# Identity products on TensorE ahead of each joint softmax tile, in the shadow of its exponential

### What is the reference?

```python
def _L0_attn_ref(x, w_q, w_k, w_v, w_o, b_o):        # x: [8, 164, 192], 12 heads of 16
    q = jnp.einsum('bne,fe->bnf', x, w_q).reshape(B, H, N, D)
    k = jnp.einsum('bne,fe->bnf', x, w_k).reshape(B, H, N, D)
    v = jnp.einsum('bne,fe->bnf', x, w_v).reshape(B, H, N, D)
    dots = jnp.einsum('bhnd,bhmd->bhnm', q, k) / jnp.sqrt(jnp.float32(D))
    attn = jax.nn.softmax(dots, axis=-1)
    out = jnp.einsum('bhnm,bhmd->bhnd', attn, v)
    out = out.transpose(0, 2, 1, 3).reshape(B, N, E)
    return jnp.einsum('bne,fe->bnf', out, w_o) + b_o

h = jnp.concatenate([image_tokens, text_tokens], axis=1)
h = h + _L0_attn_ref(_layernorm(h), ...)
h = h + _L0_ffn_ref(_layernorm(h), ...)              # 192 -> 768, gelu, 768 -> 192
```

### What does the change do?

Ahead of the wait for a tile's exponential, PE now waits for the tile to be centred (from then on the bank's old scores are read by nobody) and multiplies the 82x82 corner of the identity by itself into the first 82 columns of the tile's bank, four times for tiles 0 to 3 and eight times for tiles 4 to 7. The tile's own transposes overwrite the result.

```diff
+STIR = 8
...
             def j_transpose_probs(b, i):
                 r = i % 4
+                pe.wait_ge(j_centred, nth(b, i))
+                for _ in range(STIR if i >= 4 else STIR // 2):
+                    t.transpose(bank[r][0:NH, 0:NH], ident[0:NH, 0:NH], ident[0:NH, 0:NH])
                 pe.wait_ge(j_prob_s, nth(b, i))
                 for l in range(JR):
                     for k in range(2):
```

### What does the profiler show before the change?

How to read it: one execution, slowest core, us unless ns; L and a number is a source line. 1 busy time by engine, 2 the same in 40 slices (tenths; PEclk the granted TensorE clock), 3 DMA queues, 4 the chain that set the end, 5 groups by cost and what they waited for, 6 DMA issues and landing times. The chain is left out here.

```text
span 693.0 us, 16415 instructions
## 1 busy us (share of the span) xinstructions
PE 606.6 (88%) x6324; PEld 518.4 (75%) x6324; DVE 407.9 (59%) x964; ACT 342.7 (49%) x621; POOL 175.4 (25%) x233
## 2 busy tenths in 40 slices
PE   0697999999999999999999998978789899889768
PEld 0476787788788778878878877867568788777657
DVE  4565576767767666676776757644465474554230
ACT  0235655754664575475466455252445545642511
POOL 3543342433434334243343333100001000000000
PEclk9989999999999999999999999995669899885688
DMA  7930010010110011020011000000000000000000
GB/s 142 238 57 1 1 15 13 0 32 28 45 17 9 9 51 34 11 26 0 9 51 45 0 1 2 3 2 2 1 1 4 1 16 4 1 16 1 1 15 15
DMA packets 35908, 15.99 MB, mean 23 GB/s; under 512 B 24959, under 2 KB 35029, under 8 KB 35866
## 3 DMA queue, kind: packets, MB, share of 16 engines
q1 hardware_dynamic: 35482, 14.59, 9.4%
q0 software_dynamic: 384, 0.79, 0.6%
HBM read 14.37 MB, written 1.01 MB: 22 GB/s over the span
## 5 line engine op out<-in xcount | busy, mean ns | idle before, releaser
L402 POOL TENSOR_TENSOR ps<-ps,mx 128x512 f32<-128x512 f32 x96 | 100.1, 1043 | 210.8 <-DVE mx L810 210.8
L807 DVE TENSOR_TENSOR ps<-banks_s,mask 128x512 f32<-128x512 f32 x96 | 65.4, 681 | 49.1 <-PE banks_s L1197 49.1
L1269 PE MATMUL banks_m<-h1T,w 97*128 97x256 f32 (+1 forms) x384 | 91.3, 379 | 0.8 <-DVE h1T L885 0.8
L533 ACT ACTIVATE pT<-banks_s 128x512 f32<-128x512 f32 x96 | 53.9, 596 | 70.3 <-PE banks_s L1206 70.3
L1269 PEld LDWEIGHTS banks_m<-h1T,w 97*128 97x128 f32 (+1 forms) x384 | 70.0, 189 | 9.7 <-DVE h1T L885 1.0
L986 DVE TENSOR_REDUCE jmx<-banks_s 82x3 f32<-82x492 f32 x64 | 42.1, 658 | 55.6 <-PE banks_s L1384 55.6
L527 ACT ACTIVATE ps<-ps 128x512 f32<-128x512 f32 x96 | 60.0, 627 | 23.4 <-POOL ps L402 23.3
L1279 PE MATMUL banks_m<-w,f 128*128 128x192 f32 x384 | 68.9, 330 | 0.0
L810 DVE TENSOR_REDUCE mx<-ps 128x4 f32<-128x512 f32 x96 | 65.9, 686 | 3.3
L1206 PE MATMUL banks_s<-ident,ps 128*128 128x128 f32 x384 | 57.1, 278 | 10.6 <-ACT ps L527 10.6
L1279 PEld LDWEIGHTS banks_m<-w,f 128*128 128x128 f32 x384 | 61.7, 190 | 4.6 <-issue 4.6
(11 more groups left out here) (165 smaller groups left out, 1054.1 us busy)
## 6 DMA issues: line engine op xcount, KB each, us to landing
w<-in_w SPq DMA_DIRECT2D x8, 576.0 KB, 4.1
ln<-in_ln SPq DMA_DIRECT2D x8, 192.0 KB, 3.0
jw<-in_jw SPq DMA_DIRECT2D x2, 576.0 KB
hid<-in_patches SPq DMA_DIRECT2D x1, 864.0 KB
out<-jout SPq DMA_DIRECT2D x8, 96.0 KB
wqk<-in_wqkv SPq DMA_DIRECT2D x8, 72.0 KB
wv<-in_wqkv SPq DMA_DIRECT2D x4, 144.0 KB
hid<-in_conv_w SPq DMA_DIRECT2D x1, 576.0 KB
```

What stands on the lines that cost most here:

```text
L402: g.tensor_tensor(ps[i][:], ps[i][:], m, ALU.subtract).then_inc(s_centred, 1)
L533: a.activation(pT[i][:].rearrange("p r t -> p (r t)"), turned_bank(i), ACT.Copy).then_inc(s_pT, 1)
L807: v.tensor_tensor(ps[i][:].rearrange("p (u j) t -> p u j t", u=2), score_bank(i).rearrange("p (u j t) -> p u j t", u=2, j=2), m, ALU.add). ...
L1269: i = t.matmul(up_at(y, c)[:, q * 2 * T:(q + 1) * 2 * T], w1[0:kdim(k), k, m * 128:(m + 1) * 128], h1T[0:kdim(k), k, :], start=(k == 0), s ...
```

### What were the times without the change?

| what | value |
|---|---|
| time, median of 3 runs | 690.31 us (689.95 to 692.9) |
| profiled execution, own time / span | 694.86 us / 693.0 us |
| mean granted clock of PE | 0.928 |
| busy, PE / PE weight load / DVE / ACT / POOL | 606.6 / 518.4 / 407.9 / 342.7 / 175.4 us |
| the joint softmax's six transposes a tile (L1393) | 384 in all, 261 ns mean, 42.2 us busy |
| exponential of a joint tile (L612) | 64 in all, 609 ns mean, 38.5 us busy |

### Did it help?

Run time went up by 3.0%.

The changed kernel took 713.35 us (709.68 to 715.33, 4 runs) beside 691.61 us of the kernel before (689.95 to 694.07, 4 runs): ratio 1.0305, 95% interval 1.0248 to 1.0363. It is slower; 685.5 us was predicted, and the time lies outside the range. Ratios and their intervals leave out the few runs that were slow for their kernel at a low granted clock; medians and ranges include them.

A forecast was written before the change was run, and what follows sets the result against it. The joint layer was taken to alternate between stretches with PE busy throughout and stretches where it waits and its clock then falls. From 690.3 us, 9 us cost less 14 us gain made 685.3; predicted 685.5 us, range 676 to 697.

The forecast's parts named there:

- TensorE is idle for 39.9 us, in 36 waits, ahead of the tiles' transposes.: Joint layer: PE was taken to sit idle 39.9 us in 36 waits before tiles' transposes, room for the added products.
- Of the 12 us of products ahead of tiles without a wait, 7 us lie on the path, and 2 us more come from tiles at half clock.: Cost: some 28 tiles without a wait, 0.43 us each, 12 us of PE work; 7 on the path plus 2.
- One product costs 0.072 us at full clock.: Unit cost of an added PE product: eighteen transposes took 1.29 us at full clock, 0.072 us each; 0.147 at half.
- Eight products hide under the exponential at full clock and delay a tile at half clock.: Where PE waits: eight take 0.58 us under the exponential's 0.61; at half clock 1.18, delaying a tile about half a microsecond.
- The filled waits keep the clock up, worth 14 us.: Joint layer gain: 5 us near 512 us, 5 us from 621 to 645 us, 4 us from 491 and 550 us.
- The fall near 512 us: Joint layer: this clock fall should be averted, worth 5 us, half of the 10 us at half clock.
- The long stretch from 621 to 645 us: Joint layer: this stretch should be back at full clock some 10 us sooner, worth 5 us.
- The way to end slower: the products don't keep the clock up, since the deciding gaps lie before a tile is centred, and the cost stands alone, 699 us.: Strongest slower case: no clock gain, 9 us cost alone with half-clock tiles behind it, 699 us; slower by over 0.5%: 0.21.

### Why was the prediction wrong?

The prediction said 685.5 us, 0.7% faster than the 690.3 us that it started from; the kernel took 713.35 us beside 691.61, and in a second comparison 710.2 beside 694.22.

The main cause is the products' own time on TensorE, which works its matmuls in order: 384 products of 0.073 us are 28.0 us more busy time (606.6 to 634.6 us), and only 10.6 us of idle time (86.4 to 75.8 us) took them up. To take the clock's part out, the span is multiplied by the mean granted clock, which estimates the span at full clock. With products only ahead of the 47 tiles that TensorE had reached without a wait (284 of them, 20.7 us), this rose by 18.8 us; ahead of the other 17 tiles (100 products, 7.3 us) it rose by 3.2 us and the time did not change (694.48 us beside 697.35). The full change adds 20.2 us by the same measure. In the changed kernel's trace a tile whose exponential had ended at 544.56 us is turned only from 546.38 us on, after eight products begun at 545.74 us. The Trainium skill, "TensorE: Matmul & The Clock Gate", section "Part 2: What happens when you issue a matmul", says that matmuls stay in program order; the trace agrees.

Step by step:

- *TensorE is idle for 39.9 us, in 36 waits, ahead of the tiles' transposes.* This step failed first, and the sum hung on it. The row that it was read from adds the matmul's waits (17.5 us, 17 times) and the weight load's (22.3 us, 19 times), and both are the same idle array. So 47 tiles had no wait worth the name, not 28 (64 less 36), and their products are 20.7 us, not 12.
- *Of the 12 us of products ahead of tiles without a wait, 7 us lie on the path, and 2 us more come from tiles at half clock.* Wrong in size: about 20 us. Where TensorE has a backlog it is the engine that the rest waits for: a stretch with four tiles that it reached out of MLP products went from 8.83 to 11.06 us between two batches of scores, nearly the whole 2.3 us of their 32 products. There was no reason in the rows to discount 12 us to 7.
- *One product costs 0.072 us at full clock.* Right; it was read from the time that 18 in a row took, and not from the 0.261 us mean of one. The Trainium skill, "TensorE: Matmul & The Clock Gate", section "Back-to-back issue gap", says that in a stream of weight loads and matmuls the spacing is set by both, pipelined; the trace agrees, with eight pairs in 0.57 to 0.64 us (546.80 to 547.37 and 545.74 to 546.38 us) where the row of one matmul alone lasts 0.234 us.
- *Eight products hide under the exponential at full clock and delay a tile at half clock.* Right in kind: at half clock the tiles came every 1.92 us instead of 1.28. It matters in few stretches, for the products ahead of the 17 waiting tiles cost 3.2 us all told.
- *The filled waits keep the clock up, worth 14 us.* This failed too. The profiled joint layer was at half clock for 92 us before and 89 us after, worth under 2 us; by the mean clock of the repeated runs (0.9313 to 0.9417) it is 95.3 against 82.6 us over the whole run, worth 6. The fall near 512 us, which was to be averted, came all the same at 515 us; with products only ahead of the 17 waiting tiles it did not come in the profiled execution, so that products can avert a fall is suggested by one execution, and the full set did not. The long stretch from 621 to 645 us, which was to end some 10 us sooner, came later and was longer, from 642 to 676 us. Some falls follow light times that lie before a tile is centred (488 to 491 us) or while TensorE waits for gelus between two table loads (554 us), and there no product stands. The one at 515 us came behind four tiles that had their products and 1.16 us of idle time, and the one at 642 us, which began the longest stretch, among such tiles; why their products did not keep the clock up stays open.
- *The way to end slower: the products don't keep the clock up, since the deciding gaps lie before a tile is centred, and the cost stands alone, 699 us.* This was the right mechanism in the main, with its cost of 9 us sized at less than half of the measured 20; its reason for the clock fits some of the falls and not the two at 515 and 642 us.

The added wait for the centred tile is not the cause: alone, with no products, it left the span times the granted clock at 645.1 us against 645.3. That the products are too few is no reason either, though they do act on the clock: twice as many raised it from 0.929 to 0.948, which gave back 12 us and cost 41 us of work (725.39 us).

### What carries over to other kernels?

Filler work on an in-order engine can hide only in waits that exist, and even there some of it may show (3.2 us of 7.3 here); count the waits tile by tile from the timeline, and count TensorE's matmul and weight-load rows as one engine's idle time, not as two. In a stage that TensorE bounds, charge each filler product its full spacing. Credit the clock with nothing for a fall whose light time the filler doesn't cover, and with little for one that it does: two of seven falls came behind or among tiles that had their products. Span times granted clock, compared over several runs, tells added work from a changed clock.

### What did the runs show of the hardware that was not expected?

- The clock's share differs from run to run of one kernel: 0.932 to 0.951 in six runs of the changed one, 0.924 to 0.938 for the kernel before on one chip, where its times went from 689.65 to 700.34 us. Span times clock stayed within 5.2 us over the six runs of the changed kernel.
- More activity did not raise the clock steadily. None: 0.931 (0.929 on the chip of the 768); 192 products: 0.925; 384: 0.942; 768: 0.948. Why 192 products lowered it, so that half the change cost nearly as much as all of it (706.61 against 710.2 us), stays open.
- A fall came with little idle time ahead of it. After four tiles with their products TensorE was idle for 1.16 us in the row before 513.78 us, its longest wait there, and the clock fell within the window from 514 us. From 512 to 514 us the matmul row was busy for 0.83 us of 2:

```profile
513.78 0.82 PEld L1385 LDWEIGHTS banks_s<-hid 16*82 16x82 f32 x24 [1.16 <-issue]
```

```profile
512.00:514.00 2.00, 0.83 (x12) 0.66 (x15) 0.00 (x0) 1.67 (x4) 0.00 (x0) 1.00 0.00 0
514.00:516.00 2.00, 2.00 (x30) 1.78 (x26) 1.02 (x2) 0.00 (x0) 0.00 (x0) 0.87 0.04 8
516.00:518.00 2.00, 2.00 (x8) 1.60 (x7) 1.97 (x4) 0.99 (x2) 0.00 (x0) 0.50 0.00 0
```
